# Folding the lower bound of half a scale into the comparison and the sign multiplication of a ternary quantizer

## The chip, the cores and the metric

The kernel runs on one core of one Trainium2 chip. The metric is the device time of one execution in microseconds (us); the figure given for a kernel is the median of its runs.

## What is computed

One block of a transformer with adaptive layer norm: modulation from a small input `c`, layer norm, causal attention with 16 heads over four sequences of 256 rows and 256 columns, a gated residual, a second layer norm, and a gated feed-forward layer with an RMS norm, whose two weight matrices are quantized to three values first. The change lies in that quantization alone:

```python
def ternary_quant(w_fp32, g=64):
    w = w_fp32.astype(jnp.bfloat16)
    w_g = w.reshape(-1, g)
    scale = jnp.clip(jnp.mean(jnp.abs(w_g), axis=-1, keepdims=True), 1e-08, None)
    q = jnp.clip(jnp.round(w_g / scale), -1, 1)
    w_hat = (q * scale).reshape(w.shape)
    return w + jax.lax.stop_gradient(w_hat - w)
```

## The kernel before

Every engine has its instructions in one list, written out by hand in the order in which it runs them, with waits on semaphores between them. PE is the matmul engine, DVE the vector engine, ACT the scalar engine, POOL the GpSimd engine, SP the one that issues most transfers.

The work on the four sequences b = 0 to 3 is interleaved: layer norm, projection to queries, keys and values, scores once by query (DVE takes their maxima, L991) and once by key (ACT takes exponentials, L597), weighing the values (L1561), turning the heads (L1569) and dividing (`divided`, L1019 and L1020), turning y (L1455), the output projection (L1581), the residual (L1029) and the moments of the second layer norm (L911 to L915). Then come the feed-forward matmuls (L1591, `gate_up`, and L1609, `down`). The last stretch of the kernel holds feed-forward work for sequences 2 and 3.

The weights are quantized once, beside the work on sequences 0 and 1, in three chunks of 128 x 2048 two-byte (bf16) elements: chunks 0 and 1 are `w_gate_up`, chunk 2 is `w_down`. For chunk i:

- ACT writes the weights as bf16, `wb` (L632), and the magnitudes `wmag` come from ACT (L637) or DVE (L1067); DVE writes `wsign`, which is plus or minus two (L1083).
- PE sums the magnitudes of each group of 64 (`group_sums`, L1658), and ACT, once DVE, writes them times half over 64 into `half` (`scales_out`, L641 and L1075).
- DVE then goes over the chunk with five steps of 2048 elements: `least_scales` (L1079, `half` and a constant), `above_half` (L1088, `wmag` becomes 1 where the magnitude is above half a scale), `scaled` (L1092, `half` times `wsign`), `ternary` (L1096, their product), `less_weights` (L1100) and `plus_weights` (L1104). Counting `least_scales` these are six instructions a chunk.
- ACT writes the result as the operand of the matmuls (`wguT`, `wdnT`, L585).

For chunks 0 and 1 the six steps stand in DVE's list in pairs, ahead of `magnitudes(2)` and of the maxima of sequence 1 (only `plus_weights(1)` comes after those). For chunk 2 they stand one by one between `moments2(0)` and the maxima of sequence 2, with `modulated1(2)` (L937, what PE's next projection L1477 reads), `heads_low(2, .)` (L976 and L978) and `h2_low(0)` (L1034, what `gate_up(0, .)` reads) in between.

POOL's list has waits on these steps: `gated_proj` (L347) waits for `magnitudes(2)`, `biased_x(1)` (L352, L353) for `plus_weights(1)`, `inverse_deviation2(0)` (L320, L321) for `moments2(0)` and for the third `least_scales`, and the four masks `causal(1, .)` (L342) for `above_half`, `scaled`, `ternary` and `plus_weights` of chunk 2, one each. PE's `weigh_values(0, 1)` (L1561) waits for the first maxima of sequence 1.

Of the kernel before, what the change touches and what calls it, by code (L numbers as in the profile page):

```python
# [9 lines left out]
ALU = mybir.AluOpType  # L10
# [7 lines left out]
LN_EPS = 1e-5  # L18
RMS_EPS = 2.0 ** -23
GROUP = 64  # L20
MASKED = -1e30
GU = 4
NQUAD = 4
# [12 lines left out]
def adaln_block(nc, x, w_attn, w_proj, w_gate_up, w_down, wmod, c_cols, b_cols, bv_cols, b_proj, ident_in, const_in, out):  # L36
# [16 lines left out]
    with ctx:  # L53
        def sb(name, shape, dt=F32):
            return ctx.enter_context(nc.sbuf_tensor(name, shape, dt))

        def sem(name):
            return ctx.enter_context(nc.semaphore(name))
# [11 lines left out]
        wmag = sb("wmag", [P, NQ], BF16)  # L70
        half = sb("half", [P, NQ], BF16)
# [51 lines left out]
        with ExitStack() as start:  # L123
            def early(name, shape, dt=F32):
                return start.enter_context(nc.sbuf_tensor(name, shape, dt))
            wraw = early("wraw", [P, NQ])
            wb = early("wb", [P, NQ], BF16)
            wsign = early("wsign", [P, NQ], BF16)
# [23 lines left out]
            down_half_done, down_tile_done, exps_done, gate_rows_done, gate_rows_out_done, gate_up_done, gated_done,  # L152
            gated_proj_done, gates_done, group_sums_done, h2_high_done, h2_low_done, halve_squares_done,
            heads_high_done, heads_low_done, heads_out_done, hidden_done, hidden_high_done, hidden_low_dve,
            hidden_low_pool, inverse_deviation1_done, inverse_deviation2_done, inverse_rms_done, least_scales_done,
            less_weights_done, magnitudes_act, magnitudes_dve, maxima_done, mean_squares_done, modulated1_act,
            modulated1_dve, modulated2_done, modulated_rest_done, modulation_done, moments1_done, moments2_done,
            normalized1_done, normalized2_done, normalized_rest_done, output_done, plus_weights_done, proj_bias_done,
            project_out_done, project_qk_done, project_v_done, residual_done, scaled_done, scales_out_act,
            scales_out_dve, scores_by_key_done, scores_by_query_done, shift_out_act, shift_out_dve, silu_c_done,  # L160
            silus_done, split_maxima_done, square_sums_done, squares_act, squares_pool, ternary_done,
            tile_square_sums_done, turn_heads_done, turn_max_done, turn_x1_done, turn_x_done, turn_y_done,
            value_bias_done, values_out_act, values_out_dve, weigh_values_done, weighed_out_act, weighed_out_dve,
            weight_signs_done, weights_bf16_done, widened_done, y_out_act, y_out_dve
        ) = (sem(n) for n in (
            "above_half_done", "add_squares_done", "biased_x_done", "causal_done", "columns_out_done",
            "divided_done", "down_done", "down_half_done", "down_tile_done", "exps_done", "gate_rows_done",
            "gate_rows_out_done", "gate_up_done", "gated_done", "gated_proj_done", "gates_done", "group_sums_done",
            "h2_high_done", "h2_low_done", "halve_squares_done", "heads_high_done", "heads_low_done",
            "heads_out_done", "hidden_done", "hidden_high_done", "hidden_low_dve", "hidden_low_pool",  # L170
            "inverse_deviation1_done", "inverse_deviation2_done", "inverse_rms_done", "least_scales_done",
            "less_weights_done", "magnitudes_act", "magnitudes_dve", "maxima_done", "mean_squares_done",
            "modulated1_act", "modulated1_dve", "modulated2_done", "modulated_rest_done", "modulation_done",
            "moments1_done", "moments2_done", "normalized1_done", "normalized2_done", "normalized_rest_done",
            "output_done", "plus_weights_done", "proj_bias_done", "project_out_done", "project_qk_done",
            "project_v_done", "residual_done", "scaled_done", "scales_out_act", "scales_out_dve",
            "scores_by_key_done", "scores_by_query_done", "shift_out_act", "shift_out_dve", "silu_c_done",
            "silus_done", "split_maxima_done", "square_sums_done", "squares_act", "squares_pool", "ternary_done",
            "tile_square_sums_done", "turn_heads_done", "turn_max_done", "turn_x1_done", "turn_x_done",
            "turn_y_done", "value_bias_done", "values_out_act", "values_out_dve", "weigh_values_done",  # L180
            "weighed_out_act", "weighed_out_dve", "weight_signs_done", "weights_bf16_done", "widened_done",
# [3 lines left out]
        def bank(j):  # L185

            return PS[j // 2][:, j % 2, :]
# [95 lines left out]
        def chunk(i):  # L283

            return slice(i * QW, (i + 1) * QW)
# [19 lines left out]
        def _(pool):  # L305
# [21 lines left out]
            def inverse_deviation2(b):  # L327

                return inverse_deviation(B + b)
# [73 lines left out]
            pool.wait_ge(project_out_done, 1)  # L403
            gated_proj(2).then_inc(gated_proj_done, 1)
            pool.wait_ge(moments2_done, 1)
            pool.wait_ge(least_scales_done, 3)
            inverse_deviation2(0).then_inc(inverse_deviation2_done, 1)
            pool.wait_ge(exps_done, 10)
            pool.wait_ge(above_half_done, 3)
# [118 lines left out]
        def _(act):  # L528
# [110 lines left out]
            def scales_out(n, at):  # L639

                return nc.scalar.activation(half[:, n * BANK:(n + 1) * BANK], bank(at), ACT.Copy, scale=0.5 / GROUP)  # L641

# [256 lines left out]
        def _(dve):  # L899
# [24 lines left out]
            def moments2(b):  # L924

                return moments(xs[:, b, :, :], B + b)
# [146 lines left out]
            def scales_out(n, at):  # L1073

                return nc.vector.tensor_scalar(half[:, n * BANK:(n + 1) * BANK], bank(at), 0.5 / GROUP, None, ALU.mult)  # L1075

            def least_scales(i):

                return nc.vector.tensor_scalar(half[:, chunk(i)], half[:, chunk(i)], 0.5e-8, None, ALU.max)  # L1079

            def weight_signs(i):

                return nc.vector.tensor_scalar(wsign[:, chunk(i)].bitcast(I16), wb[:, chunk(i)].bitcast(I16), -0x8000, 0x4000,  # L1083
                                               ALU.bitwise_and, ALU.bitwise_or)

            def above_half(i):

                return nc.vector.tensor_tensor(wmag[:, chunk(i)], wmag[:, chunk(i)], half[:, chunk(i)], ALU.is_gt)  # L1088

            def scaled(i):  # L1090

                return nc.vector.tensor_tensor(half[:, chunk(i)], half[:, chunk(i)], wsign[:, chunk(i)], ALU.mult)  # L1092

            def ternary(i):

# [12 lines left out]
            for i in range(2):  # L1108
                nc.vector.memset(nparts[i][:, :, :, 3], -MASKED).then_inc(spare_ready, 1)
            dve.wait_ge(spare_ready, 3)  # L1110
# [47 lines left out]
            weight_signs(2).then_inc(weight_signs_done, 1)  # L1158
            dve.wait_ge(scales_out_act, 3)
            dve.wait_ge(scales_out_dve, 1)  # L1160
            least_scales(0).then_inc(least_scales_done, 1)
            dve.wait_ge(scales_out_act, 7)
            least_scales(1).then_inc(least_scales_done, 1)
            dve.wait_ge(least_scales_done, 1)
            above_half(0).then_inc(above_half_done, 1)
            dve.wait_ge(least_scales_done, 2)
            above_half(1).then_inc(above_half_done, 1)
            dve.wait_ge(above_half_done, 1)
            dve.wait_ge(weight_signs_done, 1)
            scaled(0).then_inc(scaled_done, 1)  # L1170
            dve.wait_ge(above_half_done, 2)
            dve.wait_ge(weight_signs_done, 2)
            scaled(1).then_inc(scaled_done, 1)
            dve.wait_ge(scaled_done, 1)
            ternary(0).then_inc(ternary_done, 1)
# [31 lines left out]
            residual(0, 4).then_inc(residual_done, 1)  # L1207
            dve.wait_ge(residual_done, 1)
            moments2(0).then_inc(moments2_done, 1)
            least_scales(2).then_inc(least_scales_done, 1)  # L1210
            dve.wait_ge(least_scales_done, 3)
            above_half(2).then_inc(above_half_done, 1)
            dve.wait_ge(turn_x_done, 3)
            modulated1(2, 2).then_inc(modulated1_dve, 1)
            dve.wait_ge(above_half_done, 3)
            dve.wait_ge(weight_signs_done, 3)
            scaled(2).then_inc(scaled_done, 1)
            dve.wait_ge(scaled_done, 3)
            ternary(2).then_inc(ternary_done, 1)
# [814 lines left out]
```

## Time and profile before

| | us |
|---|---|
| median of 3 runs (lowest 161.49, highest 162.15) | 161.94 |
| the profiled execution, its own time | 161.59 |
| its span, first to last instruction | 159.8 |
| busy in the span: PE | 149.9 (94%) |
| busy in the span: DVE | 112.8 (71%) |
| busy in the span: ACT | 106.9 (67%) |
| busy in the span: POOL | 83.4 (52%) |

The profile is of one execution; what lies around its span is 161.59 - 159.8 = 1.8 us. Busy shares are means over stretches with different limits. In the timeline views a row is one instruction, or several of one form that follow each other, and the duration of such a row runs from the first start to the last end. An instruction's start can lie some 80 ns ahead of the end of the one before it on the same engine.

### The profile page before, as it was taken

The numbers are of one execution on the slowest core, as the hardware profiler recorded it, in microseconds if no ns is written. First come the engines' busy times: TensorE is split into PE (matmuls) and PEld (weight loads), VectorE is DVE, ScalarE is ACT, GpSimd is POOL, SyncE is SP. The second block draws the span as 40 slices with busy tenths as digits, with TensorE's granted clock in tenths as the row PEclk, the third lists the DMA queues.
The fourth block names the chain that finished last, engine by engine and source line by source line (L and its number), as shares of the span: only waits on it lengthen the run. The fifth ranks groups of instructions, "written<-read, shape, count | busy, mean of one in ns | idle before, by whom it ended". The sixth has DMA issues, their size and how long they took to land.

```text
span 159.8 us, 4519 instructions
## 1 busy us (share of the span) xinstructions
PE 149.9 (94%) x1937; PEld 126.1 (79%) x1939; DVE 112.8 (71%) x215; ACT 106.9 (67%) x166; POOL 83.4 (52%) x93
## 2 busy tenths in 40 slices
PE   6999999999897799999999999999999889999990
PEld 2777686877674678889988878997887679999990
DVE  1366889999999998887996267795244553648653
ACT  3139999999691689853419997276955666855820
POOL 5236089200799895225597632025997305466521
PEclk9999999999999999999999999999999999999999
DMA  4999960250000001120000033100000020000101
GB/s 125 368 383 416 375 207 4 35 234 4 4 0 4 0 4 49 66 86 0 6 0 4 0 119 115 37 0 4 0 4 2 0 70 0 0 0 4 66 0 66
DMA packets 8155, 11.43 MB, mean 72 GB/s; under 512 B 1092, under 2 KB 7108, under 8 KB 7752
## 3 DMA queue, kind: packets, MB, share of 16 engines
q1 hardware_dynamic: 7576, 11.08, 19.7%
q8 instruction: 15, 0.25, 0.7%
q10 hardware_dynamic: 560, 0.07, 0.3%
q14 instruction: 4, 0.03, 0.1%
HBM read 8.52 MB, written 1.06 MB: 60 GB/s over the span
## 4 chain that ended last, share of the span: by engine, by line
PE 67%; DVE 18%; ACT 10%; issue 3%; DVEq 0%; ACTq 0%
PE PS L1591 16%; PE PS L1477 7%; PE PS L1609 6%; PE PS L1581 5%; PE PS L1561 4%; PE PS L1485 3%; PE PS L1407 3%; DVE nparts L991 3%; PE PS L1455 3%; PE PS L1504 3%; PE PS L1534 2%; ACT wb L632 2%; DVE half L1079 2%; PE PS L1619 2%; PE PS L1514 2%
## 5 line engine op out<-in xcount | busy, mean ns | idle before, releaser
L991 DVE TENSOR_REDUCE nparts<-PS 128x6 f32<-128x768 f32 x32 | 28.9, 950 | 6.0 <-PE PS L1514 6.0
L1591 PE MATMUL PS<-h2p,wguT 128*128 128x256 f32 x240 | 31.8, 288 | 0.0
L1591 PEld LDWEIGHTS PS<-h2p,wguT 128*128 128x128 f32 x240 | 29.7, 191 | 0.5
L597 ACT ACTIVATE probs<-PS 128x768 f32<-128x768 f32 x32 | 24.1, 812 | 3.3 <-PE PS L1544 3.1
L363 POOL TENSOR_TENSOR hsq<-hsq 128x512 f32<-128x512 f32 x11 | 14.2, 1294 | 16.2 <-ACT hsq L627 10.6
L613 ACT ACTIVATE sg<-PS 128x512 f32<-128x512 f32 x15 | 8.9, 594 | 15.8 <-PE PS L1591 15.8
L342 POOL TENSOR_SCALAR_AFFINE_SELECT probs<-probs 128x1024 f32<-128x1024 f32 x12 | 15.1, 1273 | 7.1 <-DVE wmag L1104 2.9
L1477 PE MATMUL PS<-hT,wqk 128*128 128x256 f32 x64 | 15.6, 388 | 0.2
L1038 DVE TENSOR_TENSOR hb<-sg,PS 128x512 f32<-128x512 f32 x15 | 10.3, 686 | 7.6 <-ACT sg L613 7.4
L1477 PEld LDWEIGHTS PS<-hT,wqk 128*128 128x128 f32 x64 | 11.7, 190 | 2.8 <-ACT hT L555 0.5
L622 ACT ACTIVATE hp<-hb 128x512 fp32r<-128x512 f32 (+1 forms) x17 | 10.1, 602 | 5.5 <-DVE hb L1038 4.3
L1609 PE MATMUL PS<-wdnT,hp 128*128 128x256 f32 x96 | 13.5, 288 | 0.0
L1609 PEld LDWEIGHTS PS<-wdnT,hp 128*128 128x128 f32 x96 | 12.0, 190 | 0.3 <-issue 0.2
L320 POOL TENSOR_TENSOR rstd<-vareps,expo 128x2 f32<-128x2 f32 x8 | 6.6, 827 | 10.6 <-DVE nmean L915 9.7
L1561 PE MATMUL PS<-probs,vz 128*32 128x256 f32 (+1 forms) x256 | 11.6, 328 | 0.4 <-DVE nparts L991 0.4
L347 POOL TENSOR_TENSOR wg<-wpr,gate 128x512 f32<-128x512 f32 x4 | 5.1, 1279 | 12.1 <-DVE wmag L1067 12.1
L359 POOL TENSOR_TENSOR hsq<-hb 128x512 f32<-128x512 f32 (+1 forms) x8 | 7.9, 987 | 6.4 <-DVE hb L1038 3.6
L281 POOL TENSOR_TENSOR hp<-hb,hp 128x512 fp32r<-128x512 f32 x6 | 7.7, 1280 | 5.5 <-ACT hp L622 5.5
L540 ACT ACTIVATE xn<-xs,nbias,rstd 128x256 f32<-128x256 f32 x15 | 8.2, 597 | 3.3 <-POOL nbias L321 3.2
L1561 PEld LDWEIGHTS PS<-probs,vz 128*32 128x32 f32 x256 | 7.3, 110 | 3.9 <-DVE nparts L991 0.5
L281 DVE TENSOR_TENSOR hp<-hb,hp 128x512 fp32r<-128x512 f32 (+1 forms) x11 | 7.9, 735 | 2.8 <-ACT hp L622 2.6
L1581 PE MATMUL PS<-wg,yT 128*128 128x256 f32 x32 | 7.9, 389 | 1.4 <-ACT yT L605 1.4
(142 smaller groups left out, 331.4 us busy)
## 6 DMA issues: line engine op xcount, KB each, us to landing
wraw<-in_w_gate_up SPq DMA_DIRECT2D x2, 1024.0 KB, 10.5
xs<-in_x SPq DMA_DIRECT2D x4, 256.0 KB, 5.7
wmod_sb<-in_wmod SPq DMA_DIRECT2D x1, 1024.0 KB, 10.1
wraw<-in_w_down SPq DMA_DIRECT2D x1, 1024.0 KB, 15.4
gate<-gates SPq DMA_DIRECT2D x1, 1024.0 KB, 4.7
k_stack<-k_stack SPq DMA_DIRECT2D x8, 128.0 KB, 2.1
out_x<-ob SPq DMA_DIRECT2D x8, 128.0 KB, 1.8
wmod_sb<-in_wmod SPq DMA_DIRECT2D x2, 256.0 KB, 4.0
```

Source lines behind the costliest of these rows:

```text
L281: return ops.tensor_tensor(hp[:, 1, hs, :], hb[:, hs, :], hp[:, 0, hs, :].bitcast(F32), ALU.subtract)
L342: return nc.gpsimd.affine_select(out=diagonal, in_=diagonal, compare_op=ALU.is_ge, fill=0.0, base=0, pattern=[[0, 4], [0, QB], [1, P]], ch ...
L363: return nc.gpsimd.tensor_tensor(hsq[:, 0:2, :], hsq[:, 0:2, :], hsq[:, 2 * u:2 * u + 2, :], ALU.add)
L597: return nc.scalar.activation(probs[:, u, 2 * h:2 * h + 2, :], two_banks(at)[:, :, 0:HW], ACT.Exp, scale=SCALE)
L622: return nc.scalar.activation(hp[:, 0, hs, :], hb[:, hs, :], ACT.Copy)
L991: return nc.vector.tensor_reduce(nparts[b % 2][:, u, 2 * h:2 * h + 2, 0:3], two_banks(at)[:, :, 0:HW].rearrange("p a (k n) -> p a k n", n= ...
L1038: return nc.vector.tensor_tensor(hb[:, 2 * u:2 * u + 2, :].rearrange("p a n -> p (a n)"), sg[:, u % 2, :], bank(at + 1), ALU.mult)
L1477: last = mm(bank(at)[:, s * T:(s + 1) * T], wqk[:, k, s * C + t * P:s * C + (t + 1) * P], hT[b % 2][:, k, :], start=(k == 0), stop=(k == C ...
L1561: last = mm(bank(at)[ROWS * j:ROWS * (j + 1), r * T + kb * P:(r + 1) * T], vz[b % 2][:, kb, h, :], p[:, P:HW] if kb == 0 else p[:, 0:P], s ...
L1581: last = mm(bank(at)[:, q * C:(q + 1) * C], yT[:, k, q * P:(q + 1) * P], wg[b % 2][:, k, :], start=(k == 0), stop=(k == CT - 1))
L1591: last = mm(bank(at + g)[:, i * T:(i + 1) * T], wguT[:, n % CT, col:col + P], h2p[:, n // CT, n % CT, :], start=(n == 0), stop=(n == 2 * C ...
L1609: last = mm(bank(at)[:, q * C:(q + 1) * C], hp[:, part, i, q * P:(q + 1) * P], wdnT[:, i, :], start=(i == 0 and q == 0 and part == 0), sto ...
```

## The change

The three `least_scales` are removed. The comparison and the multiplication by the sign become one instruction form each that reads two tensors and a constant, `scalar_tensor_tensor`, which computes (first op0 constant) op1 second: the maximum of `half` and a constant, compared with `wmag` or multiplied by `wsign`. The waits on `least_scales_done` go, POOL's too.

```diff
+LEAST = 0.5 * 1.0011717677116394e-08
...
             pool.wait_ge(moments2_done, 1)
-            pool.wait_ge(least_scales_done, 3)
             inverse_deviation2(0).then_inc(inverse_deviation2_done, 1)
...
-            def least_scales(i):
-
-                return nc.vector.tensor_scalar(half[:, chunk(i)], half[:, chunk(i)], 0.5e-8, None, ALU.max)
...
             def above_half(i):
 
-                return nc.vector.tensor_tensor(wmag[:, chunk(i)], wmag[:, chunk(i)], half[:, chunk(i)], ALU.is_gt)
+                return nc.vector.scalar_tensor_tensor(wmag[:, chunk(i)], half[:, chunk(i)], LEAST, wmag[:, chunk(i)], ALU.max, ALU.is_lt)
 
             def scaled(i):
 
-                return nc.vector.tensor_tensor(half[:, chunk(i)], half[:, chunk(i)], wsign[:, chunk(i)], ALU.mult)
+                return nc.vector.scalar_tensor_tensor(half[:, chunk(i)], half[:, chunk(i)], LEAST, wsign[:, chunk(i)], ALU.max, ALU.mult)
...
             dve.wait_ge(scales_out_act, 3)
             dve.wait_ge(scales_out_dve, 1)
-            least_scales(0).then_inc(least_scales_done, 1)
+            above_half(0).then_inc(above_half_done, 1)
             dve.wait_ge(scales_out_act, 7)
-            least_scales(1).then_inc(least_scales_done, 1)
-            dve.wait_ge(least_scales_done, 1)
-            above_half(0).then_inc(above_half_done, 1)
-            dve.wait_ge(least_scales_done, 2)
             above_half(1).then_inc(above_half_done, 1)
...
             moments2(0).then_inc(moments2_done, 1)
-            least_scales(2).then_inc(least_scales_done, 1)
-            dve.wait_ge(least_scales_done, 3)
             above_half(2).then_inc(above_half_done, 1)
```

DVE's list around chunks 0 and 1, before (names are tensors, what is written ahead of the arrow, what is read behind it):

```order
L1079 TENSOR_SCALAR half<-half 128x2048 [waits scales_out_dve,scales_out_act]
L1079 TENSOR_SCALAR half<-half 128x2048 [waits scales_out_act]
L1088 TENSOR_TENSOR wmag<-wmag,half 128x2048 [waits least_scales_done] x2
L1092 TENSOR_TENSOR half<-half,wsign 128x2048 [waits weight_signs_done,above_half_done] x2
L1096 TENSOR_TENSOR wmag<-wmag,half 128x2048 [waits scaled_done] x2
```

And with the change:

```order
L1085 SCALAR_TENSOR_TENSOR wmag<-half,wmag 128x2048 [waits scales_out_dve,scales_out_act]
L1085 SCALAR_TENSOR_TENSOR wmag<-half,wmag 128x2048 [waits scales_out_act]
L1089 SCALAR_TENSOR_TENSOR half<-half,wsign 128x2048 [waits weight_signs_done,above_half_done] x2
L1093 TENSOR_TENSOR wmag<-wmag,half 128x2048 [waits scaled_done] x2
```

Two instructions of one tensor are gone, and four of two tensors have become four of two tensors and a constant; the waits on ACT's `scales_out` now stand at the comparisons.

DVE's list from the end of `moments2(0)` to `ternary(2)`, with the change:

```order
L916 TENSOR_REDUCE nmean<-stat 128x2
L1085 SCALAR_TENSOR_TENSOR wmag<-half,wmag 128x2048
L938 TENSOR_SCALAR hT<-PS,modc 128x256 [waits turn_x_done]
L938 TENSOR_SCALAR hT<-PS,modc 128x256
L1089 SCALAR_TENSOR_TENSOR half<-half,wsign 128x2048 [waits weight_signs_done,above_half_done]
L1093 TENSOR_TENSOR wmag<-wmag,half 128x2048 [waits scaled_done]
```

Here one `least_scales` stood between the first row and the second; nothing else changes its place.

## Rows read from the trace of the kernel before

**Rows 1.** The page: shares of the chain that ended last, by engine

```profile
PE 67%; DVE 18%; ACT 10%; issue 3%; DVEq 0%; ACTq 0%
```

**Rows 2.** The chain, in order of time, 27.8 to 58.8: start, length, what

```profile
27.83 2.36 DVE half L1079 x2
...
41.01 3.46 DVE nparts L991 x4
...
55.79 1.00 DVE hT L937 x2
...
56.84 1.99 PE PS L1477 x8
```

**Rows 3.** Stretches: length, then busy us of PE, PEld, DVE, ACT, POOL, granted clock

```profile
27.80:41.00 13.20, 12.96 (x258) 10.82 (x260) 13.20 (x14) 12.70 (x21) 1.23 (x1) 1.00 0.24 84
41.00:46.90 5.90, 4.98 (x103) 3.53 (x96) 5.80 (x11) 4.75 (x7) 5.67 (x5) 1.00 0.00 0
...
66.00:104.00 38.00, 38.00 (x590) 33.08 (x591) 27.14 (x50) 23.33 (x35) 17.39 (x18) 1.00 0.13 40
```

**Rows 4.** Timeline of DVE: start, length, engine, line, op, out<-in, count [idle before]

```profile
30.11 2.35 DVE L1088 TENSOR_TENSOR wmag<-wmag,half 128x2048 bf16<-128x2048 bf16 x2
32.38 2.35 DVE L1092 TENSOR_TENSOR half<-half,wsign 128x2048 bf16<-128x2048 bf16 x2
34.65 2.35 DVE L1096 TENSOR_TENSOR wmag<-wmag,half 128x2048 bf16<-128x2048 bf16 x2
```

**Rows 5.** Groups of instructions by form on DVE: busy us, mean ns of one | idle before

```profile
L976 DVE SCALAR_TENSOR_TENSOR q_low<-PS,bqk,q_stack 128x256 fp32r<-128x256 f32 x4 | 1.9, 480 | 2.4 <-ACT k_stack L580 2.4
L1061 DVE SCALAR_TENSOR_TENSOR ob<-ob,rinv,xs 128x256 f32<-128x256 f32 x8 | 3.5, 479 | 0.1
L978 DVE SCALAR_TENSOR_TENSOR k_stack<-PS,bqk,k_stack 128x512 fp32r<-128x512 f32 x4 | 3.0, 740 | 0.0
L1056 DVE TENSOR_TENSOR ob<-PS,gate 128x256 f32<-128x256 f32 x6 | 2.3, 418 | 1.0 <-PE PS L1609 1.0
L1034 DVE TENSOR_TENSOR h2p<-h,h2p 128x512 fp32r<-128x512 f32 x4 | 2.7, 684 | 1.1 <-ACT h2p L609 1.1
```

**Rows 6.** Instructions by tile, all of the kernel: duration ns least/median/most, first and last start

```profile
L1079 DVE TENSOR_SCALAR half<-half x3: 679/1261/1757, 27.8 to 53.4; 128x2048 bf16<-128x2048 bf16 x3
L1096 DVE TENSOR_TENSOR wmag<-wmag,half x3: 1210/1212/2012, 34.6 to 57.9; 128x2048 bf16<-128x2048 bf16 x3
```

**Rows 7.** Timelines of POOL and DVE around the first and the last `least_scales`

```profile
27.25 1.78 POOL L337 TENSOR_TENSOR ob<-grow_sign,grow_mag 4x512 f32<-4x512 f32 x1
...
52.79 1.27 POOL L347 TENSOR_TENSOR wg<-wpr,gate 128x512 f32<-128x512 f32 x1
53.35 1.26 DVE L1079 TENSOR_SCALAR half<-half 128x2048 bf16<-128x2048 bf16 x1
54.65 1.23 DVE L1088 TENSOR_TENSOR wmag<-wmag,half 128x2048 bf16<-128x2048 bf16 x1
54.76 1.69 POOL L320 TENSOR_TENSOR rstd<-vareps,expo 128x2 f32<-128x2 f32 x1 [0.69 <-DVE half L1079]
```

**Rows 8.** Timelines of DVE and PE from `scaled(2)` to `gate_up(0, 0)`

```profile
56.70 1.21 DVE L1092 TENSOR_TENSOR half<-half,wsign 128x2048 bf16<-128x2048 bf16 x1
57.95 2.01 DVE L1096 TENSOR_TENSOR wmag<-wmag,half 128x2048 bf16<-128x2048 bf16 x1
60.43 0.48 DVE L976 SCALAR_TENSOR_TENSOR q_low<-PS,bqk,q_stack 128x256 fp32r<-128x256 f32 x1 [0.47 <-ACT k_stack L580]
62.97 0.68 DVE L1034 TENSOR_TENSOR h2p<-h,h2p 128x512 fp32r<-128x512 f32 x1
63.70 2.25 PE L1591 MATMUL PS<-h2p,wguT 128*128 128x256 f32 x16
```

**Rows 9.** Timeline of PE at its wait for the maxima of sequence 1

```profile
41.10 0.46 PE L1514 MATMUL PS<-consts 32*128 32x256 bf16 x16
41.93 1.51 PE L1561 MATMUL PS<-probs,vz 128*32 128x256 f32 x32 [0.37 <-DVE nparts L991]
```

More of the change, by code:

```diff
@@ L154, in adaln_block @@
             heads_high_done, heads_low_done, heads_out_done, hidden_done, hidden_high_done, hidden_low_dve,
[L155 to L164, printed above, removed]
+            hidden_low_pool, inverse_deviation1_done, inverse_deviation2_done, inverse_rms_done, less_weights_done,
+            magnitudes_act, magnitudes_dve, maxima_done, mean_squares_done, modulated1_act, modulated1_dve,
+            modulated2_done, modulated_rest_done, modulation_done, moments1_done, moments2_done, normalized1_done,
+            normalized2_done, normalized_rest_done, output_done, plus_weights_done, proj_bias_done, project_out_done,
+            project_qk_done, project_v_done, residual_done, scaled_done, scales_out_act, scales_out_dve,
+            scores_by_key_done, scores_by_query_done, shift_out_act, shift_out_dve, silu_c_done, silus_done,
+            split_maxima_done, square_sums_done, squares_act, squares_pool, ternary_done, tile_square_sums_done,
+            turn_heads_done, turn_max_done, turn_x1_done, turn_x_done, turn_y_done, value_bias_done, values_out_act,
+            values_out_dve, weigh_values_done, weighed_out_act, weighed_out_dve, weight_signs_done,
+            weights_bf16_done, widened_done, y_out_act, y_out_dve
         ) = (sem(n) for n in (
@@ L170, in adaln_block @@
             "heads_out_done", "hidden_done", "hidden_high_done", "hidden_low_dve", "hidden_low_pool",
[L171 to L178, printed above, removed]
+            "inverse_deviation1_done", "inverse_deviation2_done", "inverse_rms_done", "less_weights_done",
+            "magnitudes_act", "magnitudes_dve", "maxima_done", "mean_squares_done", "modulated1_act",
+            "modulated1_dve", "modulated2_done", "modulated_rest_done", "modulation_done", "moments1_done",
+            "moments2_done", "normalized1_done", "normalized2_done", "normalized_rest_done", "output_done",
+            "plus_weights_done", "proj_bias_done", "project_out_done", "project_qk_done", "project_v_done",
+            "residual_done", "scaled_done", "scales_out_act", "scales_out_dve", "scores_by_key_done",
+            "scores_by_query_done", "shift_out_act", "shift_out_dve", "silu_c_done", "silus_done",
+            "split_maxima_done", "square_sums_done", "squares_act", "squares_pool", "ternary_done",
             "tile_square_sums_done", "turn_heads_done", "turn_max_done", "turn_x1_done", "turn_x_done",
```

## The prediction

> **What bounds the kernel now.** I read the page first: 67% of the chain that ended last is PE, 18% DVE [rows 1]. A mean over stages does not price an edit, so I went to the chain in order of time. It enters DVE at the first `least_scales` at 27.83, is still in DVE in the maxima of sequence 1 at 41.01, and comes through DVE once more at 55.79, in `modulated1(2)`, which releases PE's projection at 56.84 [rows 2]. The stretches say the same: from 27.8 to 41.0 DVE is busy 13.20 of 13.20 us, and from 41.0 to 46.9 5.80 of 5.90 [rows 3]. So nearly every microsecond that DVE gains or loses ahead of 46 goes to the end. From 66 to 104 PE is busy 38.00 of 38.00 us [rows 3]: a delay that reaches PE by 66 is kept there, since nothing in it waits for another engine and could be made up.
>
> **The price of the new instruction.** The trace has no `scalar_tensor_tensor` on two-byte elements. What it has:
> - `tensor_tensor` on 2048 two-byte elements: 1212 ns [rows 6], started every (32.38 - 30.11) / 2 = 1.135 us [rows 4].
> - `tensor_tensor` on four-byte elements: 418 ns for 256, 684 for 512 [rows 5], so 1.04 ns an element. At that slope 2048 would take 684 + 1536 x 1.04 = 2.28 us: two-byte operands halve it.
> - `scalar_tensor_tensor` on four-byte elements: 480 ns for 256, 740 for 512 [rows 5], 1.02 ns an element, and 56 to 62 ns more than `tensor_tensor` of that size.
>
> The upper bound is the four-byte rate: 740 + 1536 x 1.04 = 2.34 us, started every 2.26 (0.08 less, as 1.212 against 1.135). The lower bound is that this form too is halved: 1.212 + 0.06 = 1.27 us, started every 1.19. I take the upper one, 2.26, because it is the slope of this very operation, and the halving is shown for another one.
>
> The Trainium skill, Vector Engine (DVE) Microarchitecture Reference, section Performance modes — why throughput varies by op and dtype, lists copy, cast, tensor_scalar and tensor_tensor as the operations for which two elements a cycle are enabled. By that list the price is the upper bound; no row here shows the two-byte form.
>
> The same page, section Points that are easy to get wrong, says that this form with two non-bf16 sources in SBUF runs at half throughput. The rows differ: `output` reads two four-byte tensors of SBUF and takes 479 ns, `heads_low` reads one of its two from PSUM and takes 480 [rows 5]. If bf16 nevertheless ran at twice the four-byte rate, the sum would be that of the first rival.
>
> **Chunks 0 and 1 (from 27.83).** Before, the two `least_scales` take 30.11 - 27.83 = 2.28 us. One of them took 1757 ns where 679 is the least [rows 6]: it started at 27.83 while POOL's L337 ran to 27.25 + 1.78 = 29.03, and ended 0.56 later [rows 2, 7]. So 1.08 is a wait for POOL, and 1.20 is the two steps. `tensor_tensor` also waits for POOL: one of three `ternary` took 2012 ns in place of 1212 [rows 6]. I therefore let the first comparison inherit the 1.08. ACT's seventh `scales_out`, for which the second comparison waits, is covered by it. Removed: 1.20. Added: two comparisons and two multiplications, each 2.26 - 1.135 = 1.125 more: 4.50. Sum: **+3.30**. Nothing covers it. The maxima of sequence 1, `magnitudes(2)` (on which POOL's gated projection waits) and the dividing all stand behind it in DVE's list; POOL and ACT follow DVE and move with it.
>
> **Chunk 2, comparison (from 53.35).** Before, 55.79 - 53.35 = 2.44 us from the third `least_scales` to `modulated1(2)`; 1.26 - 0.68 = 0.58 of it is a wait for POOL, which is in `gated_proj` until 52.79 + 1.27 = 54.06 [rows 2, 7]. POOL moves with DVE, so that wait stays. Now: 0.58 + 2.26 = 2.84, or **+0.40** on the path to PE. POOL's `inverse_deviation2(0)` no longer waits for DVE (0.69 before [rows 7]); its L320 took 1.69 beside the comparison, and I expect it to wait out the longer one. The gain of the removed wait is nil: it ended at 54.76 + 1.69 = 56.45, 0.57 after the comparison (54.65 + 1.23), and now at about 54.06 + 2.26 + 0.57 = 56.9, 0.4 later like the rest. If it gets in first instead, DVE waits up to 0.7 more.
>
> **Chunk 2, multiplication (from 56.70).** +1.125 on DVE. `ternary(2)` waits for POOL's first mask as before. Before, DVE then idled 0.47 for ACT [rows 8]; now there is no idle, and leaving the common 3.30 aside, `heads_low(2, 0)` starts at 60.43 + 0.40 + (1.125 - 0.47) = 61.5, which is 0.65 later than PE's 0.40. `h2_low(0)` ended at 62.97 + 0.68 = 63.65 and would end at 63.65 + 0.40 + 0.65 = 64.7. `gate_up(0, 0)` needs it; PE was at work on its projections, which start at 56.84, until about 64.05 (the row's start, 63.70 [rows 8], overlaps them), so it would be ready at 64.45: **+0.2**, rounded down for what `less_weights(2)` may wait less for POOL. The upper bound is one POOL mask of 1.1 us ahead of `h2_low`: +1.0.
>
> **Sum:** 3.30 + 0.40 + 0.20 = +3.90 us. On the profiled execution that is 161.59 + 3.9 = 165.5. The median of the three runs lies 0.35 above that execution, at 161.94, so the median after should be 161.94 + 3.9 = **165.8**, +2.4%.
>
> **Rivals.**
> 1. *Faster: the form runs two-byte elements at the halved price, 1.27 us.* Then chunks 0 and 1 give 4 x 0.06 - 1.20 = -0.96. The third `least_scales` gives next to nothing: PE was at work until 56.8 and takes the projection up 0.05 after `modulated1(2)` ended. Time 161.94 - 1.0 = 161.0. The deciding point is 0.3 us: if each of the four costs less than 1.20 / 4 = 0.30 more than `tensor_tensor`, the change gains. For it: `tensor_tensor` does it, and the constant costs only 60 ns in the four-byte form. Against it: from the twelve `scalar_tensor_tensor` of 256 elements to the four of 512 the slope is 1.02 ns an element, and nothing shows that it halves. Chance 9%. The Trainium skill, VectorE: DVE Perf Modes, section Rules for kernel authors, advises to minimize the number of operations; nine DVE instructions become six here, and by that rule alone this rival would hold.
> 2. *Slower yet: PE's clock.* PE's last work ahead of its wait for the maxima ends at 41.10 + 0.46 = 41.56, and it goes on at 41.93 [rows 9]; with 3.3 more it would stand still for 3.7 us. The granted clock is 1.00 in every stretch, the upper of its two levels (2.4 GHz) [rows 3], but PE has no such pause there to show what would follow. At 1.2 GHz its rows take twice as long: at most the 4.98 of PE work in 41.0 to 46.9 [rows 3], at least nothing. I take 2: 167.8. Chance 12%. The Trainium skill, TensorE: Matmul & The Clock Gate, section Rules for kernel authors, warns of such gaps between bursts.
> 3. *Less slow: the first comparison does not wait for POOL, or the delay finds slack.* Without the wait 1.08 goes: 164.7; some slack in the maxima could take as much again, 163.6. For it: what a `scalar_tensor_tensor` does beside POOL is not shown. Against it: it reads two tensors of SBUF like L1096. Chance 7%.
>
> My forecast has the remaining 72%, with its own bounds: from 165.0 (two-byte form at 1.0 ns an element, third term nil) to 167.0 (POOL first at both places).
>
> **How the numbers follow.** The range holds the forecast and most of rivals 2 and 3: 163.9 to 167.8; left out are rival 1 and the ends of the other two. About 0.5% (0.8 us) is what a measurement can tell from no change here. Rival 1 at 161.0 is 0.6% faster, so its 9% splits into 6% faster and 3% the same; I add 1% to each for slack that I do not see. Slower by over 0.5%: 89%.
>
> **What would show each step.** In the changed profile the six new instructions at 2.3 us or more (1.3: rival 1); the first of them at about 3.4, with its wait for L337; `ternary(0)` starting 3.3 after 34.65; DVE still without idle from 27.8 to 50; PE idle some 3.7 ahead of L1561, at clock 1.00 (less: rival 2); the projection at 56.84 now at about 60.5, and `gate_up(0, 0)` at 67.8; from there on the same distances to the end. The prediction is wrong if the new instruction's duration is not the four-byte rate, if PE's stretch from 66 on makes good part of the delay, or if POOL takes its turns differently.

## The result, and the profile after

The changed kernel takes 165.92 us (median of 4 runs, 165.77 to 166.16), the kernel before beside it 161.87. The ratio is 1.0242, with a 95% interval of 1.0191 to 1.0292: slower by 2.4%, 4.05 us. The profiled executions stand 166.03 - 161.59 = 4.44 us apart, the spans 164.3 - 159.8 = 4.5.

In the profiled executions of e2, e3, e5 and e9 PE's first matmuls take longer and everything behind them starts 2.1 to 3.6 us later than in the other profiles, so there only distances within the profile are read; the ratios rest on the executions that lie within 1.5% of the quickest of their kernel.

The page of the changed kernel, engines and the chain that ended last, to be set against [rows 1]:

```profile
PE 150.2 (91%) x1937; PEld 125.9 (77%) x1939; DVE 117.8 (72%) x212; ACT 106.9 (65%) x166; POOL 85.4 (52%) x93
PE 65%; DVE 25%; ACT 4%; issue 4%; DVEq 0%
```

PE and ACT are as busy as before; DVE has three instructions fewer and 117.8 - 112.8 = 5.0 us more, and its share of the chain is 25% in place of 18%.

The two new forms by tile, duration least/median/most in ns, to be set against [rows 6]:

```profile
L1085 DVE SCALAR_TENSOR_TENSOR wmag<-half,wmag x3: 2278/2853/3352, 27.9 to 56.5; 128x2048 bf16<-128x2048 bf16 x3
L1089 DVE SCALAR_TENSOR_TENSOR half<-half,wsign x3: 2276/2279/2279, 33.4 to 60.2; 128x2048 bf16<-128x2048 bf16 x3
```

An undisturbed one takes 2.28 us where `tensor_tensor` took 1.21. The comparison's 3352 is the first of the kernel, which waits for POOL: 3.35 - 2.28 = 1.07.

Timeline of DVE, against [rows 4], [rows 7] and [rows 8]:

```profile
27.92 5.55 DVE L1085 SCALAR_TENSOR_TENSOR wmag<-half,wmag 128x2048 bf16<-128x2048 bf16 x2
33.40 4.48 DVE L1089 SCALAR_TENSOR_TENSOR half<-half,wsign 128x2048 bf16<-128x2048 bf16 x2
37.80 2.35 DVE L1093 TENSOR_TENSOR wmag<-wmag,half 128x2048 bf16<-128x2048 bf16 x2
...
56.50 2.85 DVE L1085 SCALAR_TENSOR_TENSOR wmag<-half,wmag 128x2048 bf16<-128x2048 bf16 x1
59.28 0.98 DVE L938 TENSOR_SCALAR hT<-PS,modc 128x256 f32<-128x256 f32 x2
60.19 2.28 DVE L1089 SCALAR_TENSOR_TENSOR half<-half,wsign 128x2048 bf16<-128x2048 bf16 x1
62.50 2.01 DVE L1093 TENSOR_TENSOR wmag<-wmag,half 128x2048 bf16<-128x2048 bf16 x1
64.43 0.47 DVE L977 SCALAR_TENSOR_TENSOR q_low<-PS,bqk,q_stack 128x256 fp32r<-128x256 f32 x1
...
65.48 2.11 DVE L1097 TENSOR_TENSOR wmag<-wmag,wb 128x2048 bf16<-128x2048 bf16 x1
67.52 0.68 DVE L1035 TENSOR_TENSOR h2p<-h,h2p 128x512 fp32r<-128x512 f32 x1
```

From the first clip or comparison to `ternary(0)`: 34.65 - 27.83 = 6.82 before, 37.80 - 27.92 = 9.88 now, +3.06. From the third clip or comparison to `modulated1(2)`: 2.44 before, 59.28 - 56.50 = 2.78 now, +0.34. From `modulated1(2)` to `h2_low(0)`: 62.97 - 55.79 = 7.18 before, 8.24 now, +1.06. The start is 0.09 later.

POOL beside it. The first row is the operation that the first comparison waits for, the second is in `inverse_deviation2(0)`, and the last three are masks of sequence 1:

```profile
27.35 1.77 POOL L339 TENSOR_TENSOR ob<-grow_sign,grow_mag 4x512 f32<-4x512 f32 x1
...
57.16 2.77 POOL L322 TENSOR_TENSOR rstd<-vareps,expo 128x2 f32<-128x2 f32 x1
...
60.15 3.28 POOL L344 TENSOR_SCALAR_AFFINE_SELECT probs<-probs 128x1024 f32<-128x1024 f32 x1
...
63.39 2.08 POOL L344 TENSOR_SCALAR_AFFINE_SELECT probs<-probs 128x1024 f32<-128x1024 f32 x1
...
65.42 1.09 POOL L344 TENSOR_SCALAR_AFFINE_SELECT probs<-probs 128x1024 f32<-128x1024 f32 x1
```

DVE and POOL take turns here: a start on record beside the other's instruction is followed by a wait for its end. The mask that starts at 60.15 ends at 63.43, 0.96 behind the end of `scaled(2)` at 62.47, and alone it takes 1.10. `ternary(2)` waits for it and ends at 64.51, the second mask follows and ends at 65.47, the third one starts ahead of `less_weights(2)` and ends at 66.51, and `less_weights(2)`, which takes 1.2 us alone, ends at 67.59, 1.08 behind it. The third mask of before:

```profile
60.88 1.10 POOL L342 TENSOR_SCALAR_AFFINE_SELECT probs<-probs 128x1024 f32<-128x1024 f32 x1
```

PE, against [rows 8] and [rows 9]:

```profile
41.50 0.45 PE L1505 MATMUL PS<-consts 32*128 32x256 bf16 x16
45.08 1.51 PE L1552 MATMUL PS<-probs,vz 128*32 128x256 f32 x32 [3.13 <-DVE nparts L992]
...
60.32 1.99 PE L1468 MATMUL PS<-hT,wqk 128*128 128x256 f32 x8 [0.40 <-DVE hT L938]
...
68.25 2.18 PE L1582 MATMUL PS<-h2p,wguT 128*128 128x256 f32 x16 [0.72 <-DVE h2p L1035]
70.36 0.51 PE L1495 MATMUL PS<-k_stack,q_stack 32*128 32x256 f32 x8
```

The last of these rows, PE's scores by query behind `gate_up(0, 0)`, was before:

```profile
65.89 0.51 PE L1504 MATMUL PS<-k_stack,q_stack 32*128 32x256 f32 x8
```

And the stretches, against [rows 3]:

```profile
27.80:44.30 16.50, 13.92 (x279) 11.57 (x277) 16.50 (x12) 13.25 (x22) 1.32 (x1) 1.00 0.19 67
...
69.00:107.00 38.00, 38.00 (x590) 32.95 (x590) 27.27 (x52) 24.49 (x35) 18.42 (x18) 1.00 0.13 41
```

PE now stands idle 3.13 us ahead of `weigh_values(0, 1)`, 0.40 ahead of the projection (60.32, 3.48 later than before) and 0.72 ahead of `gate_up(0, 0)`. From 69 to 107 it is busy 38.00 of 38.00 us, as before from 66 to 104: what has been lost by then is kept.

### The profile page after: what moved, and what is told of

Read it like the earlier page. It is cut to its first block, busy times and chain, and to the rows that moved or that the text cites. A ratio compares the mean times of both kernels' runs of the same rounds, so it can differ in the third digit from the quotient of the medians.

```text
span 164.3 us, 4515 instructions
## 1 busy us (share of the span) xinstructions
PE 150.2 (91%) x1937; PEld 125.9 (77%) x1939; DVE 117.8 (72%) x212; ACT 106.9 (65%) x166; POOL 85.4 (52%) x93
## 3 DMA queue, kind: packets, MB, share of 16 engines
HBM read 8.52 MB, written 1.06 MB: 58 GB/s over the span
## 4 chain that ended last, share of the span: by engine, by line
PE 65%; DVE 25%; ACT 4%; issue 4%; DVEq 0%
PE PS L1582 16%; PE PS L1600 6%; PE PS L1572 5%; PE PS L1468 5%; PE PS L1552 4%; DVE half L1089 4%; DVE nparts L992 4%; PE PS L1495 3%; PE PS L1398 3%; PE PS L1446 3%; DVE wmag L1097 3%; DVE wmag L1093 3%; PE PS L1421 2%; PE PS L1476 2%; DVE wmag L1085 2%
## 5 line engine op out<-in xcount | busy, mean ns | idle before, releaser
L344 POOL TENSOR_SCALAR_AFFINE_SELECT probs<-probs 128x1024 f32<-128x1024 f32 x12 | 16.2, 1367 | 7.1 <-DVE wmag L1101 2.9
L322 POOL TENSOR_TENSOR rstd<-vareps,expo 128x2 f32<-128x2 f32 x8 | 7.7, 960 | 10.0 <-DVE nmean L916 9.8
```

What stands on the lines that cost most here:

```text
L344: return nc.gpsimd.affine_select(out=diagonal, in_=diagonal, compare_op=ALU.is_ge, fill=0.0, base=0, pattern=[[0, 4], [0, QB], [1, P]], ch ...
```

## The experiments

Unless said otherwise, the kernel before, beside which each was timed, had a median of 161.5 (e1 to e4), 162.0 (e5, e6, e8, e9) and 161.8 (e7, e10 to e12). The edits of e1, e2 and e7 are made to the kernel before, those of the others to the changed kernel; e9 and e12 are the changed kernel itself.

**e1: the fused forms for chunks 0 and 1 alone.** The condition stands in both functions; chunk 2 keeps its clip.

```diff
+                if i < 2:
+                    return nc.vector.scalar_tensor_tensor(wmag[:, chunk(i)], half[:, chunk(i)], LEAST, wmag[:, chunk(i)], ALU.max, ALU.is_lt)
...
-            least_scales(0).then_inc(least_scales_done, 1)
...
-            least_scales(1).then_inc(least_scales_done, 1)
```

> The fused forms for chunks 0 and 1 alone, chunk 2 as before. Theory (price on a stretch where DVE has no idle): removed 1.20, added 4 x 1.07, so ternary(0) starts 3.1 us later than before and the whole kernel is 3.1 us slower, about 165.0. Rival (the loss comes from the shared turns with POOL in chunk 2): less than 1 us slower, under 162.9.

Measured: 164.73, ratio 1.0209 (1.0185 to 1.0232), +3.2.

```profile
27.83 5.56 DVE L1090 SCALAR_TENSOR_TENSOR wmag<-half,wmag 128x2048 bf16<-128x2048 bf16 x2
...
37.72 2.35 DVE L1101 TENSOR_TENSOR wmag<-wmag,half 128x2048 bf16<-128x2048 bf16 x2
...
66.04 0.68 DVE L1035 TENSOR_TENSOR h2p<-h,h2p 128x512 fp32r<-128x512 f32 x1
```

From the first comparison to `ternary(0)` it is 9.89, +3.07, and from there to `h2_low(0)` the distance is that of before: 66.04 - 37.72 = 28.32 against 28.32. So some 70% of the loss by the distances (3.07 of 4.48), and 3.2 of 4.05 by the medians, is the price of the form in chunks 0 and 1, as the theory has it. PE idles 3.24 ahead of `weigh_values(0, 1)` in this kernel too.

**e2: the fused forms for chunk 2 alone.** The condition stands in both functions.

```diff
-            pool.wait_ge(least_scales_done, 3)
...
+                if i == 2:
+                    return nc.vector.scalar_tensor_tensor(half[:, chunk(i)], half[:, chunk(i)], LEAST, wsign[:, chunk(i)], ALU.max, ALU.mult)
...
-            least_scales(2).then_inc(least_scales_done, 1)
-            dve.wait_ge(least_scales_done, 3)
```

> The fused forms for chunk 2 alone, with POOL's wait on the third clip gone; chunks 0 and 1 as before. Theory: modulated1(2) 0.3 to 0.4 later, and the multiplication's 1.07 in full behind POOL's masks, so gate_up(0, 0) starts some 1.3 later: 163.2. Rival (DVE's idle 0.47 and PE's slack cover most of it, as I predicted): 0.6 slower, 162.5.

Measured: ratio 1.0123 (1.0045 to 1.0201); the four executions took 162.69, 162.72, 165.13 and 166.51. The third is the profiled one, with the slow start. The two quickest give +1.2; that they lack the slow start is told by their times alone. Chunk 2 of this kernel, DVE and PE:

```profile
55.62 2.85 DVE L1089 SCALAR_TENSOR_TENSOR wmag<-half,wmag 128x2048 bf16<-128x2048 bf16 x1
58.39 0.98 DVE L937 TENSOR_SCALAR hT<-PS,modc 128x256 f32<-128x256 f32 x2
...
66.63 0.68 DVE L1034 TENSOR_TENSOR h2p<-h,h2p 128x512 fp32r<-128x512 f32 x1
67.36 2.18 PE L1593 MATMUL PS<-h2p,wguT 128*128 128x256 f32 x16 [0.73 <-DVE h2p L1034]
```

58.39 - 55.62 = 2.77 and 66.63 - 58.39 = 8.24 are the changed kernel's distances to 0.01, with chunks 0 and 1 as before: the two losses are independent and add up (3.07 + 0.33 + 1.06 = 4.46 against 4.46 in the changed kernel). The rival, which is what I had predicted for chunk 2, falls.

**e3: no clip at all,** both forms `tensor_tensor`. The lower bound of the scale is left out of the computation.

```diff
-                return nc.vector.scalar_tensor_tensor(wmag[:, chunk(i)], half[:, chunk(i)], LEAST, wmag[:, chunk(i)], ALU.max, ALU.is_lt)
+                return nc.vector.tensor_tensor(wmag[:, chunk(i)], wmag[:, chunk(i)], half[:, chunk(i)], ALU.is_gt)
...
-                return nc.vector.scalar_tensor_tensor(half[:, chunk(i)], half[:, chunk(i)], LEAST, wsign[:, chunk(i)], ALU.max, ALU.mult)
+                return nc.vector.tensor_tensor(half[:, chunk(i)], half[:, chunk(i)], wsign[:, chunk(i)], ALU.mult)
```

> The three clips removed and both forms left as operations of two tensors; the lower bound of the scale is left out of the computation. Theory: what the removal alone is worth is 1.20 in chunks 0 and 1 and almost nothing in chunk 2, where PE's scores by key end just as the projection starts: 160.6. Rival (the removal is worth nothing, since another wait takes its place): 161.9. If chunk 2 counts in full: 160.0.

Measured: ratio 0.998 (0.995 to 1.001); no difference shown. Its three quickest executions, 160.92 to 161.07, are 0.4 to 0.5 under the quickest of the kernel before beside it, 161.43. None of the three expectations was right. DVE and PE where the 1.20 is lost:

```profile
30.07 3.43 DVE L1085 TENSOR_TENSOR wmag<-wmag,half 128x2048 bf16<-128x2048 bf16 x2
...
35.69 2.35 DVE L1093 TENSOR_TENSOR wmag<-wmag,half 128x2048 bf16<-128x2048 bf16 x2
...
42.33 0.46 PE L1505 MATMUL PS<-consts 32*128 32x256 bf16 x16
...
42.84 3.55 DVE L992 TENSOR_REDUCE nparts<-PS 128x6 f32<-128x768 f32 x4 [0.79 <-PE PS L1505]
```

DVE gains its 1.20 (35.69 - 30.07 = 5.62 against 6.82), then idles 0.79 for the scores of sequence 1, which PE ends at 42.79. So only 0.3 to 0.4 of a gain in DVE's stretch could reach PE, which itself had stood idle no more than 0.37 there [rows 9]: a gain runs into PE's own work, a loss does not.

**e4: the changed kernel with POOL's third mask behind `h2_low(0)`.**

```diff
-            pool.wait_ge(ternary_done, 3)
+            pool.wait_ge(h2_low_done, 1)
             causal(1, 2).then_inc(causal_done, 1)
```

> The changed kernel with POOL's third mask of sequence 1 waiting for h2_low(0) in place of ternary(2). Theory (the mask held less_weights(2) up by 0.9 and with it h2_low): less_weights(2) takes 1.2 in place of 2.1, PE's idle 0.72 ahead of gate_up(0, 0) goes, 0.7 faster than the changed kernel, 165.2; part may come back where plus_weights(2) now waits for the mask. Rival (the delay of gate_up is the multiplication's price itself, not the mask): unchanged within 0.2, 165.9.

Measured: 166.59, ratio 1.0277, not faster than the changed kernel as expected, and three of four executions show a mean granted clock of 0.974 or 0.975; the fourth (0.998) took 164.83, 1.1 less than the changed kernel's median, but it is a single execution. Two things happen in the profile. `less_weights(2)` no longer waits, and PE's idle time ahead of `gate_up(0, 0)` is gone:

```profile
64.03 2.01 DVE L1093 TENSOR_TENSOR wmag<-wmag,half 128x2048 bf16<-128x2048 bf16 x1
...
67.01 1.21 DVE L1097 TENSOR_TENSOR wmag<-wmag,wb 128x2048 bf16<-128x2048 bf16 x1
68.14 0.68 DVE L1035 TENSOR_TENSOR h2p<-h,h2p 128x512 fp32r<-128x512 f32 x1
...
68.88 2.18 PE L1582 MATMUL PS<-h2p,wguT 128*128 128x256 f32 x16
```

From `ternary(2)` to `h2_low(0)` 4.11 in place of 67.52 - 62.50 = 5.02: the mask was worth 0.91. And ahead of that PE's clock fell, as the stretches show (the column behind POOL's is the granted clock):

```profile
41.00:45.00 4.00, 0.87 (x32) 0.71 (x24) 4.00 (x6) 1.40 (x1) 0.68 (x1) 0.85 0.00 0
45.00:50.00 5.00, 4.90 (x39) 2.55 (x40) 3.77 (x5) 2.57 (x6) 4.92 (x5) 0.50 0.00 0
50.00:51.00 1.00, 1.00 (x7) 0.85 (x5) 0.37 (x2) 1.00 (x3) 0.92 (x2) 0.69 0.00 0
51.00:60.00 9.00, 7.46 (x136) 6.04 (x136) 8.41 (x19) 3.55 (x5) 7.33 (x7) 1.00 0.01 2
```

In the pause ahead of `weigh_values(0, 1)`, 3.23 us in this profile, it goes to 0.50 (1.2 GHz), and it comes back at about 50.6 (0.69 on average from 50 to 51). The mask that the edit moves starts some 20 us later, so the edit cannot be the cause of the fall.

**e5: only the comparison fused.** The clip is left out of the product.

```diff
-                return nc.vector.scalar_tensor_tensor(half[:, chunk(i)], half[:, chunk(i)], LEAST, wsign[:, chunk(i)], ALU.max, ALU.mult)
+                return nc.vector.tensor_tensor(half[:, chunk(i)], half[:, chunk(i)], wsign[:, chunk(i)], ALU.mult)
```

> Only the comparison is fused with the clip; the multiplication by the sign takes half the scale as it is, so the clip is left out of the product. Theory (each fused instruction costs 1.07 where DVE has no idle): chunks 0 and 1 -1.20 + 2 x 1.07 = +0.94, comparison of chunk 2 +0.34, multiplication of chunk 2 nothing, +1.3 over before. Rival (the masks of POOL, not the prices, make chunk 2's loss): +1.9 or more.

Measured: 162.71, ratio 1.0057 (1.0034 to 1.0081), +0.7 by the medians and +0.9 by the ratio, somewhat under the expected 1.3; the quickest executions of the two, 162.44 and 161.28, stand 1.16 apart.

```profile
31.41 5.55 DVE L1085 SCALAR_TENSOR_TENSOR wmag<-half,wmag 128x2048 bf16<-128x2048 bf16 x2
...
39.15 2.34 DVE L1093 TENSOR_TENSOR wmag<-wmag,half 128x2048 bf16<-128x2048 bf16 x2
...
57.85 2.85 DVE L1085 SCALAR_TENSOR_TENSOR wmag<-half,wmag 128x2048 bf16<-128x2048 bf16 x1
60.63 0.98 DVE L938 TENSOR_SCALAR hT<-PS,modc 128x256 f32<-128x256 f32 x2
...
67.80 0.68 DVE L1035 TENSOR_TENSOR h2p<-h,h2p 128x512 fp32r<-128x512 f32 x1
```

Within the profile the distances are those of the theory: the first comparison to `ternary(0)` 7.74, +0.92; the third to `modulated1(2)` 2.78, +0.34; from there to `h2_low(0)` 7.17, nothing. The rival falls: with the shorter multiplication the masks add nothing to the time of before.

**e6: the multiplication fused with a subtraction of 0.0.** The clip is left out of the product.

```diff
-                return nc.vector.scalar_tensor_tensor(half[:, chunk(i)], half[:, chunk(i)], LEAST, wsign[:, chunk(i)], ALU.max, ALU.mult)
+                return nc.vector.scalar_tensor_tensor(half[:, chunk(i)], half[:, chunk(i)], 0.0, wsign[:, chunk(i)], ALU.subtract, ALU.mult)
```

> The sign's multiplication fused with a subtraction of 0.0 in place of the maximum, so the clip is left out of the product. Theory (the form has one rate, whatever its operations): L1089 takes 2.28 us as in the changed kernel. Rival (the maximum makes it slow, and a subtraction with a multiplication runs at the rate of an operation of two tensors): 1.2 to 1.3.

**e8: the constant read from a tensor of one column,** in both forms.

```diff
-                return nc.vector.scalar_tensor_tensor(wmag[:, chunk(i)], half[:, chunk(i)], LEAST, wmag[:, chunk(i)], ALU.max, ALU.is_lt)
+                return nc.vector.scalar_tensor_tensor(wmag[:, chunk(i)], half[:, chunk(i)], least[:, 0:1], wmag[:, chunk(i)], ALU.max, ALU.is_lt)
...
+            nc.vector.memset(least[:, :], LEAST).then_inc(spare_ready, 1)
```

> The constant read from a tensor of one column in place of an immediate. Theory (the 60 ns that the four-byte rows show above an operation of two tensors are the price of the scalar read per partition, which the immediate does not pay): 2.28 becomes 2.34. Rival (the 60 ns are the form's own and the two-byte rate is slightly above one element a cycle): 2.28 as before.

Both were run once, 166.50 and 166.25; the question is the duration. The sign's multiplication in e6:

```profile
L1089 DVE SCALAR_TENSOR_TENSOR half<-half,wsign x3: 2277/2277/2277, 33.9 to 60.7; 128x2048 bf16<-128x2048 bf16 x3
```

and in e8:

```profile
L1090 DVE SCALAR_TENSOR_TENSOR half<-half,least,wsign x3: 2337/2339/3221, 32.8 to 60.3; 128x2048 bf16<-128x2048 bf16 x3
```

With the three pairs of operations tried here (maximum and comparison, maximum and multiplication, subtraction and multiplication) the rate is the same (e6, its rival falls). The 60 ns are the price of the scalar per partition, which an immediate, a constant written in the instruction, does not pay (e8, its rival falls); the 3221 is the multiplication of chunk 2, which waited for a mask of POOL in this run.

**e7: the kernel before without POOL's wait on the third clip.**

```diff
-            pool.wait_ge(least_scales_done, 3)
```

> The kernel before with nothing changed but POOL's wait on the third clip, which is removed. Theory (POOL and DVE take turns anyway, and the projection behind modulated1(2) is held by PE's scores by key): within 0.2 of before. Rival (the wait kept POOL from taking a turn ahead of DVE's comparison): 0.5 to 0.8 slower, which would be part of the changed kernel's loss.

Measured: ratio 0.9986 (0.9962 to 1.001), no difference. In the kernel before, the removed wait is worth nothing, and no part of the loss is put down to it.

**e9 and e12: the changed kernel again, on two later occasions.**

> The changed kernel once more, beside the kernel before on the same chip. PE stands idle some 3.1 us ahead of the first values of sequence 1's maxima. Theory: where PE's granted clock stays at its upper level the time is 4.1 above before; where it falls in that idle stretch, as it did in three of four executions of e4, some 1.7 is added, and those executions show a mean clock near 0.975. Rival (the order of the masks made the clock fall in e4, not the idle stretch): no execution under 0.99.

> The changed kernel on the chip of e10 and e11. Theory: where the clock stays up 4.1 over before, where it falls (mean under 0.99) up to 1.7 more; e10 is no slower than this in any pair of executions of the same start. Rival: the same times and clocks as e10.

Measured: e9 166.92, ratio 1.0298 (1.0269 to 1.0326), mean clock 0.977 to 0.986 in all six executions, four of which took 166.08 to 166.93 and the other two, one of them with the late start, more. e12 166.12, ratio 1.0274 (1.0233 to 1.0315); four executions at 0.990 to 0.996 took 165.76 to 166.27, the two at 0.982 and 0.972 took 167.03 and 167.45. Stretches of e12's profile:

```profile
46.00:47.00 1.00, 1.00 (x28) 0.69 (x20) 1.00 (x2) 0.00 (x0) 1.00 (x2) 0.83 0.00 0
47.00:48.00 1.00, 0.67 (x9) 0.28 (x3) 1.00 (x2) 0.60 (x2) 0.98 (x2) 0.50 0.00 0
48.00:49.00 1.00, 1.00 (x4) 0.42 (x3) 1.00 (x2) 1.00 (x3) 0.94 (x1) 0.50 0.00 0
```

In this profile PE stands idle 3.43 us and goes on at 45.57; the clock falls at about 46.7, once PE is back at work. An execution without a profile has only its mean clock on record, which does not say where the clock fell. The rival to e9 falls: the clock falls in the changed kernel itself, in the pause or just behind it where a profile shows the place (e4, e8, e9, e12), and in some executions and not in others. In the 39 executions of the kernel before that stand beside these runs the mean clock is never under 0.989.

**e10: nine matmuls that nobody reads in PE's pause; e11: those and e4's edit.**

```diff
+            keep_warm(9, 2)
             scores_by_query(1, 1, 2, 6).then_inc(scores_by_query_done, 1)
```

> The changed kernel with nine matmuls of 512 columns (some 1.9 us of PE work whose result nobody reads) ahead of PE's second scores by query of sequence 1, whose maxima DVE takes last, so that PE's idle stretch ahead of the values becomes some 1.2 us. Theory (PE's clock falls because of the idle stretch): granted clock 0.99 or more in all executions and the time that of the undisturbed changed kernel, 4.0 to 4.2 over before. Rival (the clock falls for another reason): it falls here as often as in the changed kernel beside it.

> e10 and e4 together. Theory: 0.9 less than e10, from the mask that no longer stands ahead of less_weights(2), and no fall of the clock: 3.2 over before. It stays slower than before, since the 3.1 of chunks 0 and 1 are the price of the form. Rival (the mask only moves the wait to a later place): within 0.2 of e10.

Measured: e10 165.79 (165.51 to 166.14), ratio 1.0236 (1.0203 to 1.0269); e11 165.05, ratio 1.0203 (1.0167 to 1.0238). The mean clock is 0.994 or more in all five and 0.996 or more in all six. The pause of e10:

```profile
40.48 1.89 PE L1398 MATMUL PS<-warm 128*128 128x512 bf16 x8 [0.16 <-issue]
...
44.52 1.51 PE L1552 MATMUL PS<-probs,vz 128*32 128x256 f32 x32 [1.00 <-DVE nparts L992]
```

With 1.00 us of idle time in place of 3.1 the clock stays up, and the time is that of the changed kernel's undisturbed executions: the rival falls. e11 takes 0.7 off e10 where 0.9 was expected, and stays 3.2 slower than before, as it had to: the 3.1 of chunks 0 and 1 are still there. No version with the clip fused beats the kernel before, and even e3, which does not clip at all, gains at most 0.5; a version that beats both and still clips did not come out of this.

## Why the prediction held, and the step that did not

- **The price of the form: right.** 2.34 was taken and 2.28 measured. The halving of `tensor_tensor` does not extend to this form with any of the operations tried (e6). That agrees with the list of the Trainium skill, Vector Engine (DVE) Microarchitecture Reference, section Performance modes — why throughput varies by op and dtype, by which the price was the upper bound. The missing 0.06 is the scalar per partition that the four-byte rows carry and the new instruction does not (e8).
- **Chunks 0 and 1: right, +3.30 said, +3.06 measured.** The whole difference is 4 x 0.06. Removed 1.20 and the wait for POOL's operation of 1.07 inherited by the comparison, both as said; rival 3, that it would not wait, falls. PE's pause was said to be 3.7 and is 3.13: 0.24 of the difference is this price, and 0.39 that PE's work ahead of it ended at 41.95 and not at 41.56, for a reason that stays open.
- **The comparison of chunk 2: right, +0.40 said, +0.34 measured.** POOL's `inverse_deviation2(0)` waited for the comparison, L322 ending at 59.93, 0.58 behind it, where 0.57 was said; its removed wait was worth nothing in the kernel before (e7).
- **The multiplication of chunk 2: the step that failed.** I said +0.2 with an upper bound of +1.0; PE shows 4.47 - 3.48 = 0.99 (its scores by query behind `gate_up(0, 0)`, 65.89 before and 70.36 now, less the shift of the projection). The wrong step was to let DVE's idle 0.47 absorb part of the 1.07 and to have `less_weights(2)` wait less for POOL. That idle time lay in front of `heads_low`, which needs no turn; the steps behind it do. `scaled(2)`, mask, `ternary(2)`, mask, mask, `less_weights(2)` run strictly one after the other across two engines, so whatever the first takes longer, the last is later by. `less_weights(2)` got its turn at 66.51, before at 61.97 (the end of the third mask in the trace of before: 60.88 + 1.10), and 4.54 later is the shift of the projection and the full 1.06. From `ternary(2)` to `h2_low(0)` it is 5.02 before (62.97 - 57.95) and 5.02 now: nothing behind `ternary(2)` gave back any of the 1.06. e4 shows how tight the queue is: take the third mask out of it, and 0.91 goes. That mask stands in the queue of the kernel before too, so the 0.91 is not a part of the loss.
- **The sum:** 3.06 + 0.34 + 0.99 + 0.09 = 4.48 against 4.44 between the profiled executions. Two prices too high by 0.3 in all and one cover too generous by 0.8 leave +3.9 against +4.4, and against +4.05 by the medians. That 165.8 lies so near to 165.92 is in part luck: the errors have opposite signs, and the medians stand 0.4 closer together than the profiled executions.
- **Rival 1 (faster): falls by its price,** 2.28 and not 1.27. Its own sum was wrong too: I let -0.96 go to the end, but only 0.3 to 0.4 of a gain reaches PE (e3). At the halved price the gain would have been some 0.4, within what I had called no change; the point of 0.30 an instruction from which it would decide was right for the sign alone.
- **Rival 2 (clock): not in the four executions of the result, but real.** Those show a mean clock of 0.995 to 0.997, and in the profiled one the clock is 1.00 on both sides of the pause. With the same pause of 3.1 to 3.4 us it fell to 0.50 in the profiles of e4, e8, e9 and e12 and stayed at 1.00 in those of e1 and e6. By the mean clock alone, counting what lies under the 0.989 of the kernel before, it fell in all six executions of e9, two of six of e12, three of four of e4, one of four of e1 and the one of e8, 13 of 26 with those of the result and e6, and in none of eleven with the pause filled (e10, e11). Where it falls the changed kernel takes 166.08 to 167.45 (e9's four and e12's two), up to 1.7 more than e12's best, against the 2 that I had taken; two of e9's, 166.08 and 166.13 at a mean clock of 0.982, took no longer than the four of the result. I gave it one chance in eight as a single outcome; it differs from one execution to the next. What decides in an execution with the pause whether it falls stays open. The Trainium skill, TensorE: Matmul & The Clock Gate, section Why this matters for your kernels, warns of such pauses (the prediction names another section for it); the runs bear the warning out, and not as a certainty.
- **The later stages gave nothing back,** as said: 38.00 of 38.00 us busy on PE.

The turns of DVE and POOL agree with the Trainium skill, SBUF — State Buffer, section Who interferes with whom, by which a DVE instruction with two inputs in SBUF and a POOL instruction that reads SBUF exclude each other: the 1.07 of the first comparison and the 3.28 us of a mask that takes 1.10 alone.

## What to carry to other kernels

Before folding two instructions into one, multiply elements by the rate of each form: here a clip cost 0.60 us, and the two instructions that took it in lost 1.07 us each. Where two engines take turns at a shared resource, a longer instruction can shift the whole queue, and idle time in front of an instruction that is not in that queue covers none of it. A delay on one engine that opens a pause on PE can cost a second time, through PE's clock, and only in some executions: read the clock of each, not the median alone.

## What the runs showed of the hardware that was not expected

- `scalar_tensor_tensor` on 2048 two-byte elements takes 2278 ns with an immediate and 2338 with a scalar read per partition; a maximum or a subtraction makes no difference (e6, e8).
- With some 3.1 to 3.4 us of idle time PE's granted clock fell to 0.50 in some executions and not in others: after a pause of 3.43 it did in e9 and e12 and not in e6. In e4's profile it fell within the pause, in those of e8, e9 and e12 1.1 to 1.3 us after PE was back at work. Some 3 to 6 us of PE's work then ran at that level (until 50.6 in e4's profile). In the eleven executions with the pause filled (1.00 us left in e10's profile, 0.80 in e11's) the mean clock never fell under 0.994.
- PE's first nine matmuls take 4.02 us in every profile compared. The single 128x512 matmuls after them take 0.38 us in the kernel before and in e7 and 0.63 in e2, e3, e5 and e9, with a granted clock of 1.00 on record in both, and all that follows is 2.1 to 3.6 us later. The cause stays open.
